# Weight-quantising jobs in another order, the last of them read in SBUF, and more switch points between two instruction threads

## The edit

- Five-bit jobs: the four of `L1_pr` first, then the four of `L1_fc`. Ternary jobs: the four of `L2_dn` first, then `L2_gu` in the order in which the chunks read them.
- The last five-bit job and the last four ternary jobs are kept in the SBUF tile where they were turned, and neither stored nor loaded. The other up slabs wait for their own job's store instead of for all stores of the matrix.
- Two vector buffers instead of one; the vectors of L1 are loaded behind the experts' slabs in the queue's order; those of the L3 scales wait for other events.
- New `yield`s on DVE in the routing and in the feed-forward steps; `Late` now passes them on. `ORDER` has new numbers throughout for all three engines.

```diff
 ORDER = {
     "pe": [
...
     "act": [
...
     "dve": [
...
-        vecs, gate_w = sb("vecs", [T, 2 * 341 + 2 * 256]), sb("gate_w", [P, KC * EXPERTS])
+        vecs = [sb(f"vecs{i}", [T, n]) for i, n in enumerate((2 * 341 + 2 * 256, D + 2 * P))]
+        gate_w = sb("gate_w", [P, KC * EXPERTS])
...
             def act(self, e):
-                self.step.late_act(e)
+                return self.step.late_act(e)
 
             def dve(self, e):
-                self.step.late_dve(e)
+                return self.step.late_dve(e)
...
                 e.tensor_scalar(p, logits, mx, None, ALU.subtract).then_inc(centred.sem, 1)
+                yield
                 e.wait_ge(*self.exped)
...
                     e.tensor_tensor(self.g[:, :], g, gs, ALU.mult).then_inc(hid_scaled.sem, 1)
+                    yield
                     e.wait_ge(*self.upped[1])
                     e.tensor_tensor(self.u[:, :], u, us, ALU.mult).then_inc(hid_scaled.sem, 1)
                     g, u = self.g[:, :], self.u[:, :]
+                    yield
                     e.wait_ge(*self.scaled[1])
...
                 e.wait_ge(*in_order.mark())
+                if self.kind != "scaled":
+                    yield
                 e.wait_ge(*self.upped[1])
...
-        def quantised_slab(store, c, at, after):
-
-            slab = Slab(store[:, at + c * SLAB:at + (c + 1) * SLAB], after)
+        class Kept:
+
+
+            def __init__(self, ap, arrived):
+                self.ap, self.arrived, self.read = ap, arrived, None
+
+        def quantised_slab(matrix, j):
+
+            job = next(job for job in jobs if (job.matrix, job.j) == (matrix, j))
+            slab = Kept(job.set.sign if job.set else job.w, job.turned) if job.kept else Slab(job.store, [job.stored])
+            job.slab = slab
             return slab, lambda k: slab.ap.rearrange("p (c k i) -> p k c i", k=KC, i=P)[:, k]
...
+                self.kept = n == INT5_JOBS - 1 or n >= INT5_JOBS + 8
...
+        ternary_order = [("L2_dn", j) for j in range(4)] + [("L2_gu", j + i) for j in range(4) for i in (0, 4)]
...
-                if self.half:
+                if self.stored:
                     e.wait_ge(*self.copied)
                     e.dma_start(self.job.store, self.job.store_view(self.job.w)).then_inc(self.stored[0], 16)
...
-            todo = [(m, j) for m in ("L1_fc", "L1_pr") for j in range(4)]
-            coming = todo + [("L2_gu", j) for j in range(2)]
+            todo = [(m, j) for m in ("L1_pr", "L1_fc") for j in range(4)]
+            coming = todo + ternary_order[0:2]
...
-            todo = [(m, j) for m, n in (("L2_gu", 8), ("L2_dn", 4)) for j in range(n)]
+            todo = ternary_order
...
-        vec = Vectors("v_kv_w", "v_kv_b", "v_q_w", "v_q_b")
         written = mlp("moe", EXPERTS, EXPERT_I, lambda c: [plain_slab(ins[w], c, EXPERT_I) for w in ("moe_g", "moe_u")],
                       lambda c: Slab(ins["moe_d"][:, c * 3 * D:(c + 1) * 3 * D]), n)
 
 
+        vec = Vectors("v_kv_w", "v_kv_b", "v_q_w", "v_q_b", buf=vec_bufs[0])
...
-        fc_done, pr_done = complete("L1_fc"), complete("L1_pr")
-        written = mlp("relu2", 4, MLP_CHUNK, lambda c: [quantised_slab(stores["L1_fc"], c, 0, fc_done)],
+        pr_done = complete("L1_pr")
+        written = mlp("relu2", 4, MLP_CHUNK, lambda c: [quantised_slab("L1_fc", c)],
                       lambda c: Slab(stores["L1_pr"][:, c * SLAB:(c + 1) * SLAB], pr_done), n)
...
-        gu_done = complete("L2_gu")
...
-        vec = Vectors("v_gamma")
+        vec = Vectors("v_gamma", buf=vec_bufs[1])
         written = mlp("silu_rms", 4, MLP_CHUNK,
-                      lambda c: [quantised_slab(stores["L2_gu"], c, at, gu_done) for at in (0, 4 * SLAB)],
+                      lambda c: [quantised_slab("L2_gu", c + at) for at in (0, 4)],
                       l2_down, n)
 
         l3_loaded = Vectors(pairs=[(s, ins[n_]) for s, n_ in zip(l3_scales, ("l3_gate_s", "l3_up_s"))],
-                            after=gu_done + complete("L2_dn"))
+                            after=[job.narrow for job in jobs[-2:]] + [jobs[INT5_JOBS - 1].slab.read])
         n = Norm(h[:, :], D, xT, written, "ln_rms", vec, 1e-24 / D)
-        vec = Vectors("v_down_s")
+        vec = Vectors("v_down_s", buf=vec_bufs[0])
```

More of the change, by code:

```diff
@@ L287, in build @@
         norm_buf = Buffer(normed_row)
-        vec_buf = Buffer(vecs)
+        vec_bufs = [Buffer(v) for v in vecs]
         e_bufs, hid_bufs = tmp_bufs, out_bufs
@@ L333, in build, with __init__ @@
         class Vectors:
-            def __init__(self, *names, pairs=None, after=()):
-                self.loaded = signal("vectors_in" + (names or ("_l3",))[0])
-                self.after, self.srcs, self.at, at = [vec_buf.free] if vec_buf.free else [], [], [], 0
+            def __init__(self, *names, buf=None, pairs=None, after=()):
+                self.loaded, self.buf = signal("vectors_in" + (names or ("_l3",))[0]), buf
+                self.after, self.srcs, self.at, at = [buf.free] if buf and buf.free else [], [], [], 0
                 if pairs:
@@ L342, in __init__ @@
                     w = ins[n].shape[1]
-                    self.at.append(vecs[:, at:at + w])
+                    self.at.append(buf.ap[:, at:at + w])
                     self.srcs.append((self.at[-1], ins[n]))
@@ L393, in __init__ @@
                 if vectors:
-                    vec_buf.free = self.normed
+                    vectors.buf.free = self.normed
                 steps.append(NormRows(self))
@@ L560, in __init__ @@
                 if head_weight:
-                    vec_buf.free = self.weighted
+                    head_weight[2].free = self.weighted
                 self.roped = roped.mark()
@@ L1134, in __init__ @@
                     if vectors:
-                        vec_buf.free = self.summed
+                        vectors.buf.free = self.summed
                 else:
@@ L1485, in __init__ @@
                 half_free[half] = self.copied
-                if half:
-                    self.stored = stored[job.matrix][job.number % 4].mark(16)
-                    job.buf.free = self.stored
+                self.stored = None
+                if half and job.kept:
+                    job.turned = self.copied
+                elif half:
+                    self.stored = job.stored = job.buf.free = stored[job.matrix][job.number % 4].mark(16)
             def pe(self, e):
@@ L1523, in __init__ @@
                 self.bank.free = self.copied
-                if part == parts - 1:
-                    self.stored = stored[job.matrix][job.number % 4].mark(16)
-                    job.set.free = self.stored
+                self.stored = None
+                if part == parts - 1 and job.kept:
+                    job.turned = self.copied
+                elif part == parts - 1:
+                    self.stored = job.stored = job.set.free = stored[job.matrix][job.number % 4].mark(16)
                 quant.append(self)
@@ L1546, in late_act @@
                 e.copy(self.dst[:, cols], self.view[:, 0:self.width]).then_inc(q_copied.sem, 1)
-                if self.part == self.parts - 1:
+                if self.stored:
                     e.wait_ge(*self.copied)
@@ L1808, in build @@
         steps.append(constants)
-        vec = Vectors("v_attn_norm", "v_qn", "v_kn")
+        vec = Vectors("v_attn_norm", "v_qn", "v_kn", buf=vec_bufs[1])
         written = attention("L0a", 4, 8, n, h)
         n = Norm(h[:, :], D, xT, written, "ln_rms", vec, 1e-6)
-        written = attention("L0f", 4, 4, n, side, nk=4, qw=(vec.at[1], vec.arrived), kw=(vec.at[2], vec.arrived))
-        n = Norm(side[:, :], D, xT, written, "rms", Vectors("v_ffn_norm"), 1e-6)
+        written = attention("L0f", 4, 4, n, side, nk=4, qw=(vec.at[1], vec.arrived, vec.buf), kw=(vec.at[2], vec.arrived, vec.buf))
+        n = Norm(side[:, :], D, xT, written, "rms", Vectors("v_ffn_norm", buf=vec_bufs[0]), 1e-6)
         emit(Combine(n.ready))
-        vec = Vectors("v_kv_w", "v_kv_b", "v_q_w", "v_q_b")
         written = mlp("moe", EXPERTS, EXPERT_I, lambda c: [plain_slab(ins[w], c, EXPERT_I) for w in ("moe_g", "moe_u")],
                       lambda c: Slab(ins["moe_d"][:, c * 3 * D:(c + 1) * 3 * D]), n)
+        vec = Vectors("v_kv_w", "v_kv_b", "v_q_w", "v_q_b", buf=vec_bufs[0])
         n = Norm(h[:, :], D, xT, written)
```

## The program it belongs to

```python
h = h + _L1_ffn_ref(...)   # relu^2; 5-bit weights: for each block of 64, 16 scales are tried
for s in SHRINKS:
    scale = base * s
    deq = jnp.clip(jnp.round(wb / scale), -QMAX, QMAX) * scale
    err = jnp.sum((deq - wb) ** 2, axis=-1, keepdims=True)
    upd = err < best_err
...
h = h + _L2_ffn_ref(...)   # silu(gate) * up, rms norm, down; ternary weights in blocks of 64
scale = jnp.clip(jnp.mean(jnp.abs(w_g), axis=-1, keepdims=True), 1e-08, None)
q = jnp.clip(jnp.round(w_g / scale), -1, 1)
```

## The kernel as it stood

| | before |
|---|---|
| median of 3 runs | 901.31 us (900.37 to 901.91) |
| profiled execution, its own time | 907.51 us |
| its span on the slowest core (core 2) | 905.7 us |
| spans of the 8 cores | 890.8 to 905.7 us |
| PE busy | 696.3 us (77%) |
| DVE busy | 695.9 us (77%) |
| ACT busy | 629.1 us (69%) |
| DMA | 114.83 MB, mean 127 GB/s |

### One profiled run, no edit

How to read it: one execution, slowest core, us unless ns; L and a number is a source line. 1 busy time by engine, 2 the same in 40 slices (tenths; PEclk the granted TensorE clock), 3 DMA queues, 4 the chain that set the end, 5 groups by cost and what they waited for, 6 DMA issues and landing times.

```text
span 905.7 us, 8562 instructions; the slowest of 8 cores (890.8 to 905.7 us)
## 1 busy us (share of the span) xinstructions
PE 696.3 (77%) x2947; PEld 322.8 (36%) x2947; DVE 695.9 (77%) x953; ACT 629.1 (69%) x630; POOL 18.9 (2%) x37
## 2 busy tenths in 40 slices
PE   2998998996698999998788795543965766356678
PEld 0333533433343444443334331121344433133333
DVE  4479998989999988788999978678499899062332
ACT  2889899895799999989988999956354552001100
POOL 6100000000000000000000000000000000000000
PEclk9887888897899999999997999975975858587589
DMA  7931022440022745454260011038972261529044
GB/s 187 316 134 58 1 79 108 144 181 7 1 82 63 255 166 182 141 176 147 70 232 1 1 46 47 0 93 259 321 245 111 102 219 28 163 63 299 36 154 152
DMA packets 42762, 114.83 MB, mean 127 GB/s; under 512 B 12208, under 2 KB 21216, under 8 KB 36704
## 3 DMA queue, kind: packets, MB, share of 16 engines
q1 hardware_dynamic: 18576, 81.78, 28.0%
q10 hardware_dynamic: 24144, 32.51, 10.7%
HBM read 99.43 MB, written 14.84 MB: 126 GB/s over the span
## 4 chain that ended last, share of the span: by engine, by line
PE 48%; DVE 25%; ACT 15%; issue 9%; SPq 1%; DMA 1%; ACTq 0%; DVEq 0%
PE half L1384 9%; PE half L1391 8%; ACT w_err L1409 8%; PE bank L1153 5%; PE bank L1031 5%; DVE errs L1428 5%; PE bank L520 5%; PE bank L886 4%; PE half L1381 3%; ACT w_int L1356 3%; PE half L1031 2%; PE bank L818 2%; PE bank L662 1%; DVE compact L715 1%; PE half L1540 1%
## 5 line engine op out<-in xcount | busy, mean ns | idle before, releaser
L1428 DVE TENSOR_REDUCE errs<-w_err 128x32 f32<-128x2048 f32 x128 | 287.9, 2279 | 48.2 <-ACT w_err L1409 47.8
L1409 ACT ACTIVATE w_err<-half 128x1024 f32<-128x1024 f32 x256 | 254.3, 1062 | 23.9 <-PE half L1391 16.5
L1356 ACT ACTIVATE w_int<-w_ratio 128x2048 uint8<-128x2048 f32 x128 | 249.8, 1953 | 5.7 <-DVE w_ratio L1320 5.7
L1384 PE MATMUL half<-w_int,w_err 128*128 128x512 fp8e4 x480 | 156.1, 409 | 53.1 <-ACT w_err L1409 52.5
L1391 PE MATMUL half<-w_int,w_err 128*128 128x512 fp8e4 x512 | 164.8, 406 | 0.0
L1384 PEld LDWEIGHTS half<-w_int,w_err 128*128 128x128 bf16 x480 | 39.2, 101 | 152.4 <-ACT w_err L1409 117.1
L1391 PEld LDWEIGHTS half<-w_int,w_err 128*128 128x128 bf16 x512 | 52.9, 103 | 75.3 <-issue 36.0
L520 PE MATMUL bank<-slab,xT 128*80 128x512 f32 (+4 forms) x152 | 65.8, 571 | 10.0 <-DMA slab<-in_L0a_wk 4.8
L1031 PE MATMUL bank<-slab,xT 128*80 128x352 f32 (+1 forms) x192 | 68.0, 491 | 0.6 <-ACT xT L483 0.5
L886 PE MATMUL bank<-slab,oT 128*80 128x512 f32 x104 | 53.7, 653 | 0.5 <-ACT oT L825 0.5
L1153 PE MATMUL bank<-slab,hidT 128*80 128x512 f32 (+1 forms) x104 | 49.4, 602 | 0.0
(11 more groups left out here) (225 smaller groups left out, 907.3 us busy)
## 6 DMA issues: line engine op xcount, KB each, us to landing
w_nat<-in_n_L_gu ACTq DMA_DIRECT2D x8, 1024.0 KB, 8.6
slab<-in_moe_d SPq DMA_DIRECT2D x8, 768.0 KB, 4.3
slab<-in_moe_g SPq DMA_DIRECT2D x8, 704.0 KB, 4.1
slab<-in_moe_u SPq DMA_DIRECT2D x8, 704.0 KB, 5.1
slab<-in_L_wo SPq DMA_DIRECT2D x5, 1024.0 KB, 9.4
slab<-in_L0a_wq SPq DMA_DIRECT2D x4, 1024.0 KB, 17.0
slab<-in_L0a_wo SPq DMA_DIRECT2D x4, 1024.0 KB, 5.5
slab<-in_L0f_wq SPq DMA_DIRECT2D x4, 1024.0 KB, 4.6
```

Source lines behind the costliest of these rows:

```text
L1356: e.activation(c.r, c.job.v, ACT.Relu, bias=QMAX, scale=-1.0 / c.n).then_inc(q_placed.sem, 1)
L1384: e.matmul(bank, minus, c.before.r[:, part].bitcast(F8), start=False, stop=True, skip_group_check=True)
L1409: e.activation(c.d[:, half * HALF:(half + 1) * HALF], halves[half][:, :], ACT.Square, bias=-QMAX * c.n).then_inc(q_sq.sem, 1)
L1428: e.tensor_reduce(c.job.errs[:, c.k, :], by_group(c.d), AX, ALU.add).then_inc(q_read.sem, 1)
```

## Measured

Change in run time: -3.9%.

The changed kernel takes 865.65 us (median of 4 runs, 865.50 to 866.66) against 901.3 us: a ratio of 0.9608, 95% interval 0.9589 to 0.9627.

A forecast was written before the change was run, and what follows sets the result against it. The search was taken to keep ACT and DVE nearly full up to about 600 us, so gains lie behind it: 14 + 15 + 4 = 33 us, less about 4, is 29, giving 872 us, range 858 to 889.

The forecast's parts named there:

- the search: Five-bit scale search up to about 600 us: ACT and DVE nearly full, no work removed, so zero gain counted.
- the ternary work: Ternary weight making on DVE after the search, until 771 us: half of 29 idle us filled, 14 us gained.
- the tail: From the last ternary product to the second layer's feed-forward sum: 35 us cut to 20, 15 us less.
- L3: Third layer's first weight load, stuck behind the vector load: a second vector buffer saves 4 of 4.6 idle us.
- collisions: Attention and ternary steps now meeting on DVE: about 4 us lost.
- the L1 sum comes 30 us earlier: First layer's feed-forward sum at 625 instead of 655.3 us, three up chunks being done before the search's last job.
- a slower search under the new turns: Rival: re-cut turn tables hold the search back by 35 us, kernel at 907 us; chance of slower 0.07.

## Review

### Why the prediction was right in its sum and wrong in its steps

The forecast was 872 us (858 to 889), 29 us less than before; measured were 865.65, 36 us less. Its terms were nothing for the search, 14 for the ternary work, 15 for the tail, 4 for L3, less 4 for collisions.

The main cause of the outcome: the last weights are used where they were turned, and the turns of the engines are laid out for that. With all jobs stored and read back again, and everything else as changed, the kernel takes 897.7 us, so 32 us of the 36 need the keeping; of these 8 belong to the five-bit job, which was stored alone too, and the other 24 to the four ternary jobs. With the keeping left in but the old turns throughout, it takes 895.1 us, so the keeping needs its turns as much. The two are worth little apart: the parts do not add up, each is measured by taking it alone out of the finished kernel. The 32 us are so many because the turns stayed as they were laid out for kept weights; with turns laid out anew for stored ones it may be less, and no run shows how much.

- **The search itself brings nothing; I count zero.** This step failed. The last error sum of the search comes 13.9 us earlier (590.9 to 577.0, medians over the cores), and with the old turns put back up to the search's end alone the kernel took 876.1 us, 10.5 more, and its search ended at 588.7. I read DVE and ACT as nearly full up to 600 us. Yet from 550 to 600 us only ACT was (46.9 of 50 us, DVE 35.8, PE 26.0), while from 200 to 250 us DVE was (47.3) and ACT idled for 16 us: two stretches with different limits, which another distribution of the layers' work can level. The new turns do: ACT is busy for 47.1 us from 200 to 250, and the experts' sum moves from 428 to 520 us.
- **With the up matrix last, the L1 sum comes 30 us earlier, as three of its chunks are done before the search ends.** This step failed. The L1 sum came 15.2 us earlier, and 13.9 of them are the search's. From the search's end to the sum it is 57.1 us after and 58.4 before. The three chunks are not done before: on core 1 the L1 attention ends at 591.4, behind the search's 577.3, and the first up product starts at 596.1. I had taken the layers to be where the old turns had them. The five-bit job kept there is still worth 8.0 us, mostly by another way than the one I named: with it stored again, a DMA issue holds ACT for 3.0 to 7.3 us, depending on the core, while the DMA engines are nearly full.
- **Of DVE's 29 idle us behind the search half can be filled: 14 us.** This step failed in size. The last ternary product does come earlier, by 16.2 us, but 13.9 of them are the search's, and 2.3 are left. On the profiled core DVE is still idle for 23.5 us between the search's end and the last product (174.1 us, 150.6 busy) against 29.5 before (173.4, 143.9 busy): 6 were filled, not 14 (9 on the four cores of the other die). Most of it went to layer work that the new turns leave behind the search, so that the stretch itself hardly got shorter.
- **The tail shrinks from 35 to 20 us: 15 less.** Right in mechanism, and slightly short in size: 35.5 to 17.8 us. The wait of 12.2 us for store and read-back is gone, and half an up product is left where a down and an up product were. What I did not see is how much hangs on it: with these jobs stored too, the trip is made two times in a row and holds up the ternary work as well, 24 us and not 15. Up to 2.3 of the 17.7 us are the clock's: the product behind the wait ran at a granted 0.52, 12 matmuls in 5.05 us, against 2.78 at 1.00.
- **A second vector buffer takes 4 us off L3.** Right: L3 went from 98.2 to 94.1 us, and with one buffer again the kernel took 869.8 us, 4.1 more (3.1 by the ratios), and L3 97.8 us.
- **About 4 us are lost where attention and ternary steps meet.** Not seen by itself. The stages add up to the measured 38 us of the span (13.9 + 2.3 + 17.7 + 4.1); if there is such a loss, it is inside the 2.3 us, and no run separates it.

So nothing was counted for the search where 13.9 us came, and 14 for the ternary work where 2.3 came. The two errors cancelled; that the total was near is luck. I named a slower search under the new turns as the way to the other side; what came near it is the kernel before with the new turns in the search alone, 915.1 us, and there the search was 7 us faster: the loss, 17.7 us up to the last ternary product, lay behind it, where the layers' work had been moved to. What stays open: the order of the jobs was never run without new turns and without keeping, so its own share is not known: order, new turns and vector buffers without any keeping bring 0.5% (0.1 to 0.8%), with turns laid out for kept weights.

### What to carry to other kernels

When two instruction streams share in-order engines, a table of turns is part of the data flow: change where the last operand comes from and the turns have to be laid out anew, or most of the gain is lost (7 us here, not 36, and some 4 of the 7 are the second vector buffer's). Look for stretches with different limits: work moved from a stretch where one engine is full to one where it idles is gained without removing any. And read at the end of a producer what its last result still has to travel before its first use; in an in-order program such a trip is paid again by whatever stands behind the waiting instruction.

### What I had not expected of the hardware

The issue of a DMA is not always cheap for the engine that makes it. The loads that ACT issued for the ternary jobs took 0.33 to 0.39 us each in most places, but 7.26 us at 620.02 in the kernel with the last five-bit job stored, 6.16 us at 626.64 with all jobs stored, and 2.95 us at 639.77 in the changed kernel, each time with the DMA engines at a share of 0.91 or more in the 8 to 14 us around it, and in the first of them the next work of ACT began only at 627.38. Busy DMA engines alone do not do it: in the kernel before no issue of ACT took over 0.6 us, though from 620 to 624 us, with the share at 0.93, one took 0.39. The Trainium skill, "DMA: Bandwidth & Descriptors", section "Issuing engines are not separate DMA queues", says that the sequencer's time to initiate a DMA is usually small relative to the DMA. The usual issue here agrees (0.39 us, against 8.0 to landing in the median); under load the measurement differs, 7.26 us, and for a case like this one the measurement decides. What exactly the issue waits for the runs do not show.
